# Layer norm spread over three engines and the softmax division moved behind the value products, in a vision tower with a mixture of experts

**Profiler page.** One profiled execution on the slowest core, in us unless ns is written; L12 is line 12 of the kernel. 1 busy time (PEld: TensorE's weight loads), 2 busy tenths in 40 slices (PEclk: granted clock), 3 DMA queues, 4 the chain that ended last, 5 costly groups with the idle time before them and its releaser, 6 DMA issues.

```text
span 181.7 us, 3472 instructions
## 1 busy us (share of the span) xinstructions
PE 161.1 (89%) x1380; PEld 138.3 (76%) x1380; DVE 73.2 (40%) x246; ACT 62.6 (34%) x168; POOL 23.2 (13%) x30
## 2 busy tenths in 40 slices
PE   6797899949599869696999999999999999999980
PEld 4585775647376654586987999999998899999950
DVE  0167985863985844912454002011114621111250
ACT  0224456536442521205412733333422305160030
POOL 8251044150222200210030000000000000000000
PEclk9999999978955975555558999999999999999996
DMA  5980475619980000000000045938475100000012
GB/s 157 399 298 25 126 260 158 229 35 360 427 371 9 0 0 0 5 0 0 0 0 4 0 121 182 389 121 344 144 321 182 49 4 0 0 0 4 0 39 100
DMA packets 6831, 22.10 MB, mean 122 GB/s; under 512 B 1024, under 2 KB 3488, under 8 KB 4768
## 3 DMA queue, kind: packets, MB, share of 16 engines
q1 hardware_dynamic: 5952, 20.64, 30.9%
q10 hardware_dynamic: 864, 1.24, 2.0%
HBM read 20.64 MB, written 0.62 MB: 117 GB/s over the span
## 4 chain that ended last, share of the span: by engine, by line
PE 74%; DVE 13%; DMA 4%; issue 2%; ACT 2%; SPq 1%; POOL 1%; DVEq 0%; ACTq 0%
PE psum L913 74%; DMA xps<-xp_dram 4%; DVE pr L598 3%; DVE mx L593 3%; DVE xn L565 2%; DVE km L587 1%; DVE nt L541 1%; DVE h L519 1%; SPq L223 1%; POOL pr L290 1%; DVE rstd L552 1%; DVE stat L525 1%; DVE nt L547 1%; ACT tokT L397 1%; ACT km L358 0%
## 5 line engine op out<-in xcount | busy, mean ns | idle before, releaser
L913 PE MATMUL psum<-tokT,w1s 128*128 128x160 f32 (+2 forms) x288 | 43.8, 311 | 1.4 <-ACT tokT L397 1.4
L913 PEld LDWEIGHTS psum<-tokT,w1s 128*128 128x128 f32 x288 | 41.6, 206 | 1.7 <-issue 1.5
L485 ACT ACTIVATE km<-psum,b1s 128x160 f32<-128x160 f32 (+2 forms) x72 | 27.0, 378 | 45.7 <-PE psum L913 41.8
L913 PE MATMUL psum<-km,w2s 128*128 128x160 f32 x256 | 36.1, 300 | 0.0
L913 PEld LDWEIGHTS psum<-km,w2s 128*128 128x128 f32 x256 | 35.1, 190 | 0.5 <-issue 0.4
L881 DVE TENSOR_SCALAR xps<-psum,b2s 128x150 f32<-128x150 f32 x16 | 6.0, 374 | 56.7 <-PE psum L913 56.7
L913 PE MATMUL psum<-wls,xps 128*114 128x256 f32 (+1 forms) x72 | 17.7, 386 | 1.6 <-DMA xps<-xp_dram 1.6
L913 PEld LDWEIGHTS psum<-wls,xps 128*114 128x114 f32 (+1 forms) x72 | 11.2, 167 | 6.2 <-DMA xps<-xp_dram 2.7
L290 POOL TENSOR_TENSOR pr<-pr,wrec 128x608 f32<-128x608 f32 x8 | 9.7, 1208 | 34.8 <-DVE wrec L612 34.8
L913 PE MATMUL psum<-const,xn 114*128 114x114 f32 (+1 forms) x24 | 5.7, 326 | 6.1 <-DVE xn L565 6.0
L913 PE MATMUL psum<-shared,xn 114*128 114x240 f32 (+1 forms) x24 | 9.6, 568 | 0.0
(11 more groups left out here) (89 smaller groups left out, 180.5 us busy)
## 6 DMA issues: line engine op xcount, KB each, us to landing
w1s<-w_dram SPq DMA_DIRECT2D x8, 1024.0 KB, 7.2
w2s<-w_dram SPq DMA_DIRECT2D x8, 1024.0 KB, 5.4
xps<-xp_dram SPq DMA_DIRECT2D x4, 342.0 KB, 7.8
wls<-wl_dram SPq DMA_DIRECT2D x3, 256.0 KB, 4.9
vz<-xn SPq DMA_DIRECT2D x32, 19.0 KB
out_dram<-hb SPq DMA_DIRECT2D x5, 114.0 KB
xps<-xp_dram ACTq DMA_DIRECT2D x1, 342.0 KB, 4.5
const<-consts_dram ACTq DMA_DIRECT2D x1, 295.5 KB, 7.1
```

The lines of the kernel that those rows point to most:

```text
L485: nc.scalar.activation(gT[:, e % 2, c, a:b], bank[F1_BANK[i % 4]][:, 0:b - a], ACT.Gelu, bias=b1s[:, e * NH + c:e * NH + c + 1]).then_inc( ...
L913: return nc.tensor.matmul(out_, lhsT, rhs, start=start, stop=stop, **kw)
```

**Starting point.**

| what | before |
|---|---|
| median of 3 runs | 185.09 us (184.86 to 185.17) |
| the profiled execution's own time | 183.66 us |
| its span | 181.7 us |
| busy PE, DVE, ACT, POOL | 161.1, 73.2, 62.6, 23.2 us |
| mean granted TensorE clock | 0.87 |
| last part of the chain | PE alone from 83.91 us on, but for 0.5 us of DVE at 137.3 us and the last addition |

**Task.**

```python
def _layernorm(x, axis=-1, eps=1e-05):
    m = jnp.mean(x, axis=axis, keepdims=True)
    v = jnp.var(x, axis=axis, keepdims=True)
    return (x - m) / jnp.sqrt(v + eps)
...
        scores = jnp.einsum('bihc,bjhc->bhij', q, k)
        ...
        scores = jnp.where(j > i, -jnp.inf, scores)
        attn = jax.nn.softmax(scores, axis=-1)
        y = jnp.einsum('bhij,bjhc->bihc', attn, v).reshape(b, t, d)
        return y @ Wu.T + bu
...
        scores = jax.nn.softmax(jnp.einsum('bsd,ed->bse', x, router_w), axis=-1)
        scores_t = jnp.swapaxes(scores, 1, 2)
        gate_vals, sel_idx = jax.lax.top_k(scores_t, capacity)
        tokens = x[b_idx, sel_idx]
        h = jnp.einsum('becd,edh->bech', tokens, w1) + b1[None, :, None, :]
        h = jax.nn.gelu(h, approximate=False)
        y = jnp.einsum('bech,ehd->becd', h, w2) + b2[None, :, None, :]
        gated = y * gate_vals[..., None]
        out = jnp.zeros_like(x).at[b_idx, sel_idx].add(gated)
...
    h = h + _L0_attn_ref(_layernorm(h, axis=-1), ...)
    h = h + _L0_ffn_ref(_layernorm(h, axis=-1), ...)
```

**Patch.** The layer norm's row sum is now accumulated by the VectorE operation that adds the rows. GpSimd makes the negative mean, ScalarE squares the deviations and sums them, and GpSimd takes the Newton step in three operations; VectorE then only normalises. The softmax weights are transposed as they come from the exponential. The values carry an added column of ones, so that the value product (now with rows of tokens on the partitions) also gives the sums of the weights; VectorE divides the products, TensorE transposes them and ScalarE copies them in two operations. For the first two units VectorE spreads the keys in one operation instead of two on each of two engines. The step lists of all engines are in a new order, and sixteen more keep_warm matmuls (products whose result nobody reads) stand around the router: eighteen in place of two.

```diff
+            def mean(g, norm):
+                n = rows(g)
+                pool.wait_ge(h_done, norm * G + g + 1)
+                nc.gpsimd.tensor_scalar(nmean[0:n, g:g + 1], hsum[0:n, g:g + 1], -1.0 / D, None,
+                                        ALU.mult).then_inc(nm_done, 1)
+
+            def rstd_step(g, norm):
+
+                n = rows(g)
+                pool.wait_ge(ssq_done, norm * G + g + 1)
+                nc.gpsimd.tensor_scalar(hve[0:n, g:g + 1], ssq[0:n, g:g + 1], -0.5 / D, -0.5 * EPS, ALU.mult,
+                                        ALU.add).then_inc(hve_done, 1)
+                pool.wait_ge(hve_done, norm * G + g + 1)
+                pool.wait_ge(r0_done, norm * G + g + 1)
+                nc.gpsimd.tensor_scalar(nt[0:n, g:g + 1], hve[0:n, g:g + 1], r0[0:n, g:g + 1], r0[0:n, g:g + 1],
+                                        ALU.mult, ALU.mult).then_inc(nt_done, 1)
+                pool.wait_ge(nt_done, norm * G + g + 1)
+                nc.gpsimd.tensor_scalar(rstd[0:n, g:g + 1], nt[0:n, g:g + 1], 1.5, r0[0:n, g:g + 1],
+                                        ALU.add, ALU.mult).then_inc(rstd_done, 1)
+
+            def residual(g):
+                nc.gpsimd.tensor_tensor(hb[0:rows(g), g, :], h[0:rows(g), g, :], bus[0:rows(g), :],
+                                        ALU.add).then_inc(hb_done, 1)
...
+            pool.wait_ge(vz_ready, 1)
+            for f in range(2):
+                nc.gpsimd.tensor_copy(
+                    vz[0:2 * S, :, f, HC, :],
+                    const[0:2 * S, C_V1 + f:C_V1 + f + 1].unsqueeze(1).to_broadcast([2 * S, B, DOUBLES])
+                ).then_inc(vz_ready, 1)
...
-            def divide_weights(p):
-                pool.wait_ge(wrec_done, p + 1)
-                weights = pr[:, p % 2, :, :, :].rearrange("p t f i -> p (t f) i")
-                nc.gpsimd.tensor_tensor(weights, weights, wrec[:, p % 2, :].unsqueeze(2).to_broadcast([128, HEADS, S]),
-                                        ALU.mult).then_inc(norm_done, 1)
...
             def first_rstd(g, norm):
 
                 n = rows(g)
-                act.wait_ge(ve_done, norm * G + g + 1)
-                nc.scalar.activation(lnv[0:n, g:g + 1], ve[0:n, g:g + 1], ACT.Ln).then_inc(ln_done, 1)
+                act.wait_ge(nm_done, norm * G + g + 1)
+                nc.scalar.activation(dev2[0:n, :], h[0:n, g, :], ACT.Square, bias=nmean[0:n, g:g + 1],
+                                     accum_out=ssq[0:n, g:g + 1]).then_inc(ssq_done, 1)
+                act.wait_ge(ssq_done, norm * G + g + 1)
+                if norm == 0 and g == 0:
+                    act.wait_ge(in_const, 16)
+                nc.scalar.activation(lnv[0:n, g:g + 1], ssq[0:n, g:g + 1], ACT.Ln, bias=const[0:n, C_EPS:C_EPS + 1],
+                                     scale=1.0 / D).then_inc(ln_done, 1)
...
             def take_yT(p):
-                act.wait_ge(pv_ps, p + 1)
-                nc.scalar.activation(
-                    yT[:, :, 2 * p * S:2 * (p + 1) * S],
-                    bank[Y_BANK][:, 0:4 * S].rearrange("p (k t) -> p k t", k=2), ACT.Copy).then_inc(yt_done, 1)
+                act.wait_ge(yt_ps, p + 1)
+                src = bank[Y_BANK][:, YT_COL:YT_COL + 2 * YR].rearrange("p (k t) -> p k t", k=2)
+                for b in range(2):
+                    last = nc.scalar.activation(yT[:, :, (2 * p + b) * S:(2 * p + b + 1) * S],
+                                                src[:, :, 64 * b:64 * b + S], ACT.Copy)
+                last.then_inc(yt_done, 1)
 
...
-                    nc.vector.tensor_tensor(h[0:n, g, :], bank[PATCH_BANK[g]][0:n, 0:D], add_a[0:n, :],
-                                            ALU.add).then_inc(h_done, 1)
                 else:
                     dve.wait_ge(o_ps, g + 1)
                     dve.wait_ge(hb_done, g + 1)
-                    nc.vector.tensor_tensor(h[0:n, g, :], bank[O_BANK[g]][0:n, 0:D], hb[0:n, g, :],
-                                            ALU.add).then_inc(h_done, 1)
...
-            def row_stats(g, norm):
-                n = rows(g)
-                dve.wait_ge(h_done, norm * G + g + 1)
-                nc.vector.bn_stats(stat[0:n, g, :], h[0:n, g, :]).then_inc(stats_done, 1)
...
-            def newton_square(g, norm):
-                n = rows(g)
-                dve.wait_ge(r0_done, norm * G + g + 1)
-                nc.vector.scalar_tensor_tensor(nt[0:n, g, 0:1], r0[0:n, g:g + 1], ve[0:n, g:g + 1], r0[0:n, g:g + 1],
-                                               ALU.mult, ALU.mult).then_inc(nt_done, 1)
...
+                    dve.wait_ge(r0_done, G)
+                nc.vector.scalar_tensor_tensor(
+                    h[0:n, g, :], bank[(O_BANK if norm else PATCH_BANK)[g]][0:n, 0:D], 0.0,
+                    hb[0:n, g, :] if norm else add_a[0:n, :], ALU.add, ALU.add,
+                    accum_out=hsum[0:n, g:g + 1]).then_inc(h_done, 1)
...
-                nc.vector.tensor_scalar(dst, src, mv[0:n, g, 0:1], rstd[0:n, g:g + 1],
-                                        ALU.subtract, ALU.mult).then_inc(xn_done, 1)
...
+                nc.vector.tensor_scalar(dst, src, nmean[0:n, g:g + 1], rstd[0:n, g:g + 1],
+                                        ALU.add, ALU.mult).then_inc(xn_done, 1)
...
-                for m in range(KM_DVE):
-                    nc.vector.tensor_scalar(km[:, :, m, t0:t0 + n],
-                                            bank[K_BANK[u]][:, 0:2 * n].rearrange("p (c t) -> p c t", c=2),
-                                            const[:, C_KM + m:C_KM + m + 1], None, ALU.mult).then_inc(km_dve, 1)
+                nc.vector.tensor_tensor(
+                    km[:, :, :, t0:t0 + n],
+                    bank[K_BANK[u]][:, 0:2 * n].rearrange("p (c t) -> p c t", c=2).unsqueeze(2).to_broadcast(
+                        [128, 2, 4, n]),
+                    const[:, C_KM:C_KM + 4].unsqueeze(1).unsqueeze(3).to_broadcast([128, 2, 4, n]),
+                    ALU.mult).then_inc(km_dve, 1)
 
             def subtract_max(p):
                 dve.wait_ge(s_ps, p + 1)
...
+            def clear_y():
+
+                dve.wait_ge(wc_done, 1)
+                nc.vector.memset(bank[Y_BANK][:, 0:DOUBLES * YC], 1.0).then_inc(y_ready, 1)
+
             def weight_sums(p):
...
+                dve.wait_ge(pv_ps, p + 1)
+                nc.vector.reciprocal(rs[:, p % 2, :, :], y_ps[:, :, :, HC]).then_inc(rs_done, 1)
+
+            def divide_y(p):
+                dve.wait_ge(rs_done, p + 1)
                 if p >= 2:
-                    dve.wait_ge(norm_done, p - 1)
-                nc.vector.reciprocal(wrec[:, p % 2, :], wsum[:, p % 2, :]).then_inc(wrec_done, 1)
+                    dve.wait_ge(yt_ps, p - 1)
+                nc.vector.tensor_tensor(ys[:, p % 2, :, :, :], y_ps[:, :, :, 0:HC],
+                                        rs[:, p % 2, :, :].unsqueeze(3).to_broadcast([128, DOUBLES, 2, HC]),
+                                        ALU.mult).then_inc(y_done, 1)
+
+            def divide(p):
+                weight_sums(p)
+                divide_y(p)
 
             def router_max(k):
                 a, b = SETS[k]
...
             subtract_max(4)
-            weight_sums(4)
-            add_rows(0, 1)
-            weight_factors(4)
-            row_stats(0, 1)
-            mean_var(0, 1)
-            var_eps(0, 1)
+            divide(3)
+            normalise(0, 1)
+            add_rows(1, 1)
 
             subtract_max(5)
-            norm_apply(0, 1)
-            weight_sums(5)
-            add_rows(1, 1)
-            weight_factors(5)
-            row_stats(1, 1)
-            mean_var(1, 1)
-            var_eps(1, 1)
+            divide(4)
+            normalise(1, 1)
+            add_rows(2, 1)
...
             subtract_max(7)
-            norm_apply(2, 1)
-            weight_sums(7)
-            add_rows(3, 1)
-            weight_factors(7)
-            row_stats(3, 1)
-            mean_var(3, 1)
-            var_eps(3, 1)
-
+            divide(6)
+            normalise(3, 1)
             router_max(0)
-            newton_square(3, 1)
             router_shift(0)
-            newton_factor(3, 1)
-            newton_apply(3, 1)
-            normalise(3, 1)
+            divide(7)
             router_sum(0)
             router_reciprocal(0)
             router_columns(0)
             router_divide(0)
             add_rows(4, 1)
...
 
             def transpose_weights(p):
-                pe.wait_ge(norm_done, p + 1)
+                pe.wait_ge(exp_done, p + 1)
...
-                    pe.wait_ge(wc_done, 1)
+                    pe.wait_ge(y_ready, 1)
                 else:
                     pe.wait_ge(yt_done, p)
+                for j in range(DOUBLES):
+                    for b in range(2):
+                        last = mm(bank[Y_BANK][64 * b:64 * b + S, YC * j:YC * j + YC],
+                                  pT[0:2 * S, p % 2, b, S * j:S * j + S],
```

(187 more changed lines are left out.)

173 lines of the change are left out of this document (60 added, 113 removed).

**Estimate beforehand.** A chain through several engines, with VectorE nearly full in the pairs, was taken to bound the time to about 84 us, TensorE alone behind it. 185.1 - 6 - 2 - 3 = 174 us, range 166 to 182 us.

**Effect.** The kernel now needs 11.4% more time.

The changed kernel took 206.26 us (median of 4 runs, 205.68 to 211.93) against 185.13 us for the kernel before: ratio 1.1136, 95% interval 1.1085 to 1.1188. It is 21 us slower; 174 us had been forecast. On the two chips of the experiments executions of one kernel scattered by several per cent along with their granted clock (the kernel with both lists mended took 185.2 to 186.7 us at 0.92 to 0.93 in six executions and 191.8 to 195.5 us at 0.88 to 0.89 in four), so ratios are given where they could be formed, and they leave such slower executions out.

A forecast was written before the change was run, and what follows sets the result against it.

The forecast's parts named there:

- 6 us less in the pairs: Pairs of images, 44 to 62 us: about 1 us net off VectorE per pair, over five or six pairs on the path.
- 2 us less in the router stage: Router stage: its two TensorE pieces, 6.01 and 7.34 us, shrink toward half if the clock holds; 2 us counted.
- 3 us less in the experts: First experts, at clock 0.50 from 86 to 90 us, stop losing about 6 us over some 12; 3 us counted.
- VectorE bounds the pairs: Pairs, 44 to 62 us: VectorE nearly full, 3.50 of 4.00 us; 1.38 us leaves per pair, 0.4 us division added.
- Slower only if the norm's hops through GpSimd and ScalarE lie on every group's path: Norm: 0.5 us more for each of twelve groups, clock low, keep-warm products delay the router; about 188 us; slower 0.09.
- The clock may hold: Router stage and first experts: TensorE's clock may stay up, not visible from the trace; 2 and 3 us counted.
- The added keep-warm products hold the clock up: Around the router: with denser pairs, the added products may hold TensorE's clock up, speeding router stage and first experts.

**Why the prediction was wrong.**

The main cause of the outcome is the new order of the steps in two engines' lists. In VectorE's list the addition of rows that ends a group's output product stands ahead of the next pair's maxima, while TensorE makes that product only behind the same pair's scores; so in three of the eight pairs of images the maxima wait 2.6, 5.2 and 5.2 us for an addition they do not need. In ScalarE's list the norm of a later group stands ahead of the exponential of a pair; so four exponentials start 2.0, 3.7, 4.4 and 3.7 us after their differences are ready. With these steps exchanged in both lists, and nothing else, the kernel took 186.6 us, 1.0033 times the kernel before (0.998 to 1.0087), in place of 1.1136 times. The Trainium skill's page "PSUM — Partial Sum Buffer", section "Engine vs sequencer instructions", calls the queues of ScalarE, VectorE and GpSimd "strict FIFO"; the trace agrees: the maxima, ready at 66.6 us, start at 71.8 us, right behind the addition.

The prediction's sum was 6 us less in the pairs, 2 us less in the router stage and 3 us less in the experts. The two traces give 23.0 us more up to the last pair's exponential, 2.3 us more from there to the first expert, and 3.1 us less behind it.

- **VectorE bounds the pairs, so about 1 us less of its work in a pair is 1 us off the path, 5 to 6 us in all.** This is the step that failed. The work did fall, from 73.2 to 60.2 us, and the division cost 0.42 us, against 0.4 us estimated. But VectorE did not bound the pairs alone: from 44 to 62 us of the kernel before it was busy for 14.2 of 18.0 us, and TensorE for 15.4. And the sum took the busy time of VectorE before as the measure of a pair after, though the change rewrote the lists. In the changed kernel VectorE is busy for 3.1 of the 10 us of a pair. The prediction laid neither of the two lists beside TensorE's; there the circle could be read before any run: scores, output product, addition, and only then the maxima of those scores.
- **Slower only if the norm's hops through GpSimd and ScalarE lie on every group's path and the clock stays low: about 188 us.** The right side, for a reason that is not the main one. With the old norm alone put back the kernel still took 1.087 times the time of the kernel before (1.0703 to 1.1041; median 205.1 us), and the exponentials and maxima waited no less. The price, 0.5 us for each of twelve norms or some 6 us (which on 185 us would make 191 and not 188), was that of longer steps and not of steps that follow one another where they had overlapped. The hops do show on the chain, where the new lists put ready work behind a norm: behind them wait the exponentials, and in the router stage the table of the picked tokens, which is ready 4.6 us after the last addition of rows, in place of 2.2 us.
- **The clock may hold; 2 us for the router stage and 3 us for the experts.** Half right. In the stage of the pairs the clock was 0.50 in every stretch from 62 to 92 us, the lower of its two levels, 1.2 GHz, in rounds where TensorE idled 1.3 to 2.5 us before the transposes of the weights. That made the waits dearer: the output product of a group took 2.05 us at that level, where an earlier one had taken 1.12 us at 1.00. The router stage became longer and not shorter. The first experts ran at 1.00, where they had run at 0.50, and the part from the first expert on took 94.7 us in place of 97.8, so the 3 us counted there were met.
- **The added keep-warm products hold the clock up.** Shown in part at most. With both lists mended and the products in place the first experts of the profiled execution ran at 0.50 all the same. With the lists mended and sixteen of the eighteen products left out the kernel took 196.9 us at a mean clock of 0.84 to 0.86, against 186.6 us at 0.93. But in the profiled executions of these two kernels 3.4 of the 6.1 us between them were there before the first such product ran, so the 10 us can't be put down to the products alone, and how much is theirs stays open. The Trainium skill's page "TensorE: Matmul & The Clock Gate", section "What's actually happening", says that "the default state is throttled, and activity releases the throttle". The traces agree only in part: the clock was low in the rounds with idle time, but in the kernel before TensorE was busy for 4.00 of the 4.00 us from 86 to 90 us, and its clock was 0.50.
- **The gain that stays missing.** With both lists mended the kernel only equals the one before. Three costs of the change can be read in the traces; no run tries any of them. First, the same fault stands at more places of VectorE's list. In the router stage the normalisations of the last two groups stand ahead of the table of the picked tokens, where they had stood behind it; with both lists mended this is still 2.5 us longer than before, and on the chain. In the pairs a normalisation that waits for GpSimd still holds the maxima of four pairs up by 1.2 to 2.2 us. Second, TensorE has more to do for a pair: at a clock of 1.00 its 32 value products took 1.22 us in place of 0.72, and the new transposes of the products 0.40 us. My estimate from these, 0.9 us for each of eight pairs, is 7 us, a term that the prediction put at nothing although TensorE was busy for 4.00 of 4.00 us in the very stretch that it read. Third, the projection of the third unit's queries and keys is now made one pair later. The last pair's exponential starts at 64.9 us in the mended kernel, and at 63.9 us with the old norm, against 60.4 us before; how the 3 to 5 us divide among these stays open.

**What to carry to other kernels.**

Busy time says what a stage could gain, not what it will: when a change rewrites the order of steps, go through every engine's list and ask for each step that waits what stands behind it, ready and held up. A step that ends a product made late in a round belongs behind the work whose input is ready early in that round. Judge the parts of a change in an order that lets them act: putting the old norm back made the kernel some 5 us faster in the changed order and 8 us slower, at a lower clock, in the mended one. And where the clock varies between executions, look where in the trace the difference begins: of the 6 us between two profiled executions, over half was there before the first step in which their kernels differ.

**What the runs showed of the hardware.**

Spreading the norm costs a chain of small steps that are not cheap for their size. On a column of 114 values GpSimd took 0.21, 0.19, 0.34 and 0.27 us, ScalarE 0.29 and 0.20 us, and the sum that goes with the squares is an instruction of its own of 0.19 us; from the start of the addition at 28.07 us to that of the normalisation at 30.93 us it took 2.9 us.

The normalisation of the first norm had taken 0.52 us in the kernel before. In the changed kernel it took 0.90 to 0.92 us in five of six groups, those in which GpSimd's addition of the bias ran at the same time. Two of them in the timeline, the first beside a copy on GpSimd, the second beside the addition:

```profile
12.72 0.76 POOL L320 COPY vz<-const 76x128 f32<-76x128 f32 x2
...
12.82 0.52 DVE L570 TENSOR_SCALAR xn<-h,nmean,rstd 114x256 f32<-114x256 f32 x1 [2.44 <-POOL rstd L305]
...
30.85 0.73 POOL L309 TENSOR_TENSOR hb<-h,bus 114x256 f32<-114x256 f32 x1
...
30.93 0.91 DVE L570 TENSOR_SCALAR xn<-h,nmean,rstd 114x256 f32<-114x256 f32 x1 [1.79 <-POOL rstd L305]
```

Two operations that both looked cheap alone got in each other's way when the new order started them together. Only VectorE's took longer: GpSimd's addition took 0.73 us in the kernel before as well, where no normalisation ran beside it. Why was not tried.
